# Expert products of five chunks computed inside the graph stages, gates applied afterwards

**Profiler page.** One profiled execution on the slowest core, in us unless ns is written; L12 is line 12 of the kernel. 1 busy time (PEld: TensorE's weight loads), 2 busy tenths in 40 slices (PEclk: granted clock), 3 DMA queues, 4 the chain that ended last, 5 costly groups with the idle time before them and its releaser, 6 DMA issues. The chain is left out here.

```text
span 3020.9 us, 38590 instructions
## 1 busy us (share of the span) xinstructions
PE 2570.4 (85%) x13932; PEld 1147.6 (38%) x13932; DVE 1882.3 (62%) x3031; ACT 1381.2 (46%) x1549; POOL 277.0 (9%) x264
## 2 busy tenths in 40 slices
PE   6895999999999999998769997887465344999999
PEld 3663222222222222222435554555255122444444
DVE  2654888888888888885479975464487345222222
ACT  1333999999999999995011110231000001222221
POOL 1220000000000000000100002302221660000000
PEclk9997999999999999998979998998787676999999
DMA  1113000000100000001021100000100021011110
GB/s 44 51 49 105 8 8 8 8 8 8 49 22 8 15 8 8 8 1 60 1 98 42 42 14 1 3 3 2 8 4 4 5 60 30 21 21 38 24 21 14
DMA packets 60701, 70.28 MB, mean 23 GB/s; under 512 B 20490, under 2 KB 46734, under 8 KB 60046
## 3 DMA queue, kind: packets, MB, share of 16 engines
q1 hardware_dynamic: 55698, 67.19, 7.7%
q0 software_dynamic: 4864, 1.27, 0.8%
HBM read 51.09 MB, written 17.34 MB: 23 GB/s over the span
## 5 line engine op out<-in xcount | busy, mean ns | idle before, releaser
L621 ACT ACTIVATE program_residual<-attention_s_ps,attention_neg_bound 128x1024 f32<-128x1024 f32 x684 | 712.9, 1117 | 37.2 <-PE attention_s_ps L539 20.6
L539 PE MATMUL attention_s_ps<-attention_q_stack,k_stacks 128*128 128x512 f16 x2048 | 521.6, 383 | 32.2 <-DMA attention_q_stack<-qk_scratch 23.8
L621 ACT ACTIVATE attention_probs<-attention_s_ps,attention_neg_bound 128x1024 f32<-128x1024 f32 x340 | 357.0, 1117 | 18.5 <-PE attention_s_ps L539 10.2
L539 PEld LDWEIGHTS attention_s_ps<-attention_q_stack,k_stacks 128*128 128x128 f16 x2048 | 158.5, 98 | 515.0 <-ACT program_residual L621 241.7
L551 PE MATMUL attention_o_ps<-program_residual,v_all 128*32 128x512 f32 x2736 | 329.0, 598 | 0.0
L645 DVE TENSOR_TENSOR attention_quad_sums<-attention_half_sums 128x1024 f32<-128x1024 f32 x256 | 313.6, 1225 | 8.7
L2445 DVE TENSOR_TENSOR moe_gated_hidden<-moe_hidden,moe_gate_rows 128x512 f32<-128x512 f32 x128 | 87.8, 691 | 342.0 <-ACT moe_hidden L2431 328.7
L2411 PE MATMUL moe_hidden_ps<-graph_normed,experts_w_sb 128*128 x512 | 243.0, 600 | 8.2 <-SPq L45 5.3
L2403 PE MATMUL moe_y_ps<-moe_gated_hidden,experts_w_sb 128*128 128x512 f32 x512 | 238.8, 594 | 0.0
L638 DVE TENSOR_TENSOR attention_half_sums<-program_residual 128x1024 f32<-128x1024 f32 x172 | 204.3, 1219 | 50.4 <-ACT program_residual L621 50.4
L638 DVE TENSOR_TENSOR attention_half_sums<-attention_probs,program_residual 128x1024 f32<-128x1024 f32 x172 | 204.4, 1219 | 43.7 <-ACT program_residual L621 43.7
(11 more groups left out here) (412 smaller groups left out, 3069.2 us busy)
## 6 DMA issues: line engine op xcount, KB each, us to landing
k_stacks<-qk_scratch SPq DMA_DIRECT2D x64, 128.0 KB, 2.9
attention_q_stack<-qk_scratch SPq DMA_DIRECT2D x64, 128.0 KB, 2.9
expert_raw<-in_edges SPq DMA_DIRECT2D x16, 512.0 KB, 5.1
moe_gate_rows<-gates_scratch SPq DMA_DIRECT2D x8, 1024.0 KB, 9.3
qkv_x_in<-in_x SPq DMA_DIRECT2D x8, 512.0 KB, 4.4
qk_scratch<-qkv_k_parts SPq DMA_DIRECT2D x32, 128.0 KB, 2.0
program_residual<-in_x SPq DMA_DIRECT2D x1, 4096.0 KB, 13.0
keys_scratch<-expert_key_chunk SPq DMA_DIRECT2D x8, 512.0 KB, 3.0
```

The costliest lines, as they stand in the source:

```text
L539: mm = nc.tensor.matmul(s_ps[:, n % AHEAD, i], kst[:, j, t * P:(t + 1) * P], qst[:, G % 2, j], start=True, stop=True)
L621: nc.scalar.activation(slot(n), s_ps[:, n % AHEAD], ACT.Exp, bias=nbias[:, h:h + 1], scale=1.0 / (QS * KS)).then_inc(exp_done, 1)
```

**Timings so far.**

| what | value |
|---|---|
| time, median of 3 | 3022.2 us (3021.59 to 3031.34) |
| profiled execution's own time | 3022.65 us |
| its span | 3020.9 us, mean granted clock 0.924 |
| busy over the span | PE 85%, DVE 62%, ACT 46%, POOL 9% |
| chain that ended last | PE, lines 2411 and 2403, from 2552 us |
| gate rows loaded for a chunk | 9.3 us from issue to landing |
| 4096 KB load of the residual | 13.0 us from issue to landing |
| DVE waiting for gathered rows, edge sums | 73.7 us in 6 waits, the longest 22.1 us |
| DVE copies of the transposed gates | 8, 676 ns each |
| ACT table load | 1283 ns |

**Task.**

```python
e_max = segment_max(e, dst)                  # edge maximum
ee = exp(e - e_max[dst])
denom = segment_sum(ee, dst)                 # edge sums
agg = segment_sum(h[src] * (ee / denom[dst]), dst) + b_gat
scores = layernorm(agg).reshape(M, HEADS, NUM_EXPERTS).mean(1)
topk_s, topk_i = top_k(scores, 2)
w = softmax(topk_s)
out = 0
for ei in range(4):
    g = where(topk_i == ei, w, 0.0).sum(-1)
    hh = gelu(x @ W1[ei] + b1[ei])           # 256 -> 512
    out = out + g[..., None] * (hh @ W2[ei] + b2[ei])
```

**Modification.** Every expert's output without its gate, tokens on partitions, is computed for chunks 0 to 4 ahead of the last stage and kept: 20 pairs of chunk and expert, 9 in the edge maximum (6 in the first two turns, 3 in the turns after them, which repeat the same three when there are more), 9 in the edge sums in the same way, 2 in the gate stage. The last stage computes chunks 5 to 7 in the same form, weighs all eight on DVE, and turns them back with products against the identity. The experts' weights are loaded in the node-features stage. The gates' transposes, their store and their loads are gone. In the edge maximum the PSUM tiles of the destination rows and of the scatter have half their size. The loop count's floor is 3 instead of 2.

```diff
+++ node_features_stage, sync
             sp.dma_start(wg[:], a["wgat"].rearrange("(k p) o -> p k o", p=P)).then_inc(loaded, 16)
+            experts.load(sp, a)
             sp.dma_start(att[:, 0], a["att_src"]...).then_inc(loaded, 16)
+++ edge_max_stage, tensor
+            def products(run, i, at, places):
+                for k in run.share(at, places):
+                    run.product(pe, k, i)
+            def edges(n, b, run, i, at, places):
+                for c in range(2, TURN):
+                    pe.wait_ge(masked, TURN * n + c)
+                    a_rows(n, b, c)
+                    products(run, i, at + c - 2, places)
+                for c in range(TURN):
+                    pe.wait_ge(rows_ready, TURN * n + c + 2)
+                    pe.wait_ge(merged, TURN * n + c + 1)
+                    nc.tensor.matmul(s_ps[:], ohlo[:, c % 2], rhs[:, c % 2]...)
+                    dst_row(n + 1, 1 - b, c)
+                    products(run, i, at + TURN - 2 + c, places)
...
+            for n in range(2 * SURE):
+                edges(n, n % 2, sure, None, PLACES * n, 2 * SURE * PLACES)
+            with pe.Fori(SURE, turns) as i:
                 for b in range(2):
+                    edges(2 * i + b, b, later, i, PLACES * b, 2 * PLACES)
+++ edge_sum_stage, tensor
+                for p in range(AHEAD):
+                    products(run, i, at + p, places)
+                for c in range(TURN):
+                    pe.wait_ge(rows_ready, TURN * n + c + 2)
...
+                    products(run, i, at + AHEAD + c, places)
+++ edge_sum_stage, scalar
+                nc.scalar.activation(ee[:, b], z[:], ACT.Exp).then_inc(e_ready, 1)
+                for p in range(PLACES):
+                    for k in run.share(at + p, places):
+                        run.answer(act, k, i)
+++ gate_stage
-                    mm = nc.tensor.transpose(t_ps[:, n % 2, j], gates[:, 4 * n + j], ident[:])
-                dve.tensor_copy(gT[:, n * CH:(n + 1) * CH], t_ps[:, n % 2]...).then_inc(t_done, 1)
-            sp.dma_start(gates_dram, gT[:]).then_inc(stored, 16)
+            for at in range(4):
+                for k in run.share(at, 4):
+                    run.product(pe, k)
+++ ExpertRun.product (PE)
+        if is_hidden:
+            if u >= 2:
+                pe.wait_ge(self.hidden_done, base + u - 1)
+            for c in range(KC):
+                mm = nc.tensor.matmul(x.h_ps[:, u % 2], x.w1[:, e, c, f * P:(f + 1) * P],
+                                      x.xn[:, c, n * CH:(n + 1) * CH], start=c == 0, stop=c == KC - 1)
+            mm.then_inc(self.hidden_ready, 1)
+            return
+        pe.wait_ge(self.hidden_done, base + u + 1)
...
+        for j in range(x.TOKENS):
+            mm = nc.tensor.matmul(x.y_ps[:, j], x.hid[:, u % 4, j * P:(j + 1) * P], x.w2[:, e, f],
+                                  start=f == 0 and j % 2 == 0, stop=f == 3, skip_group_check=True)
+        mm.then_inc(self.y_ready, 1)
+++ ExpertRun.answer (ACT)
+            nc.scalar.activation(x.hid[:, u % 4], x.h_ps[:, u % 2], ACT.Gelu, bias=x.b1[:, e, f:f + 1])\
+                .then_inc(self.hidden_done, 1)
+            return
+        if f == 3:
+            act.wait_ge(self.y_ready, base + u + 1)
+            nc.scalar.activation(x.kept(n, e), x.y_ps[:], ACT.Copy).then_inc(self.y_kept, 1)
+++ gated_sum_stage, tensor
+                if f == 0 and u:
+                    pe.wait_ge(taken, u // 4)
+                for j in range(TOKENS):
+                    mm = nc.tensor.matmul(x.y_ps[:, j], x.hid[:, u % 4, j * P:(j + 1) * P], x.w2[:, e, f], ...)
+            def turn(n):
...
+                for o in range(KC):
+                    for j in range(TOKENS):
+                        mm = nc.tensor.matmul(o_ps[:, t % 2, o, j * P:(j + 1) * P], src[:, j, o * P:(o + 1) * P], ident[:], ...)
+++ gated_sum_stage, vector
+            def weigh(dst, rows, n, e, first=False):
+                for j in range(TOKENS):
+                    g = gates[:, n * TOKENS + j, e:e + 1]
...
+                        ins = dve.scalar_tensor_tensor(dst[:, j], rows[j], g, dst[:, j], ALU.mult, ALU.add)
...
+            for p in range(PAIRS):
+                take(p)
+                if p % 2 == 0 and 1 <= p // 2 <= KEPT:
+                    add(p // 2 - 1)
+                if p % 4 == 0 and p:
+                    add(KEPT + p // 4 - 1)
+                if p % 2 == 0 and p // 2 < KEPT:
+                    keep(p // 2)
+                if p % 4 == 1 and p // 4 + 1 < NCH - KEPT:
+                    open_fresh(p // 4 + 1)
```

More of the change, by code:

```diff
@@ L968 @@
 TURN = 8
+SURE = 2
 GATHER_SEMS = 4
@@ new lines, in edges @@
+            def edges(n, b, run, i, at, places):
[6 more added lines that the diff above has]
+                    pe.wait_ge(merged, TURN * n + c + 1)
+                    nc.tensor.matmul(s_ps[:], ohlo[:, c % 2], rhs[:, c % 2].rearrange("p t h -> p (t h)"),
+                                     start=True, stop=True, skip_group_check=True).then_inc(scattered, 1)
+                    dst_row(n + 1, 1 - b, c)
+                    products(run, i, at + TURN - 2 + c, places)
+                for c in range(2):
+                    pe.wait_ge(masked, TURN * (n + 1) + c)
+                    a_rows(n + 1, 1 - b, c)
+                    products(run, i, at + 2 * TURN - 2 + c, places)
@@ L1880, in _, with copy_rows, edges @@
-            copy_rows(0, 0)
-            with act.Fori(0, turns) as i:
+            turns = act.value_load(plan[0:1, 3:4], min_val=SURE + 1, max_val=EC // TURN // 2)
+            def copy_rows(n, b, g):
+                half = slice(g * TURN // 2, (g + 1) * TURN // 2)
+                act.wait_ge(d_ready, 2 * n + g + 2)
+                nc.scalar.activation(dbc[:, b, half], d_ps[:], ACT.Copy).then_inc(d_done, 1)
+            def edges(n, b, run, i, at, places):
+                for p in range(PLACES):
+                    if p == TURN - 2 + TURN // 2 - 1:
+                        act.wait_ge(masked, TURN * n + 1)
+                        act.sem_inc(passed, 1)
+                        copy_rows(n + 1, 1 - b, 0)
+                    if p == 2 * TURN - 3:
+                        copy_rows(n + 1, 1 - b, 1)
+                    for k in run.share(at + p, places):
+                        run.answer(act, k, i)
@@ L1882, in _ @@
+            for g in range(2):
+                copy_rows(0, 0, g)
+            for n in range(2 * SURE):
+                edges(n, n % 2, sure, None, PLACES * n, 2 * SURE * PLACES)
+            with act.Fori(SURE, turns) as i:
                 for b in range(2):
[L1883 to L1886, removed]
+                    edges(2 * i + b, b, later, i, PLACES * b, 2 * PLACES)
@@ L2129, in _ @@
         def _(pe):
-            turns = pe.value_load(plan[0:1, 3:4], min_val=2, max_val=EC // TURN // 2)
+            turns = pe.value_load(plan[0:1, 3:4], min_val=SURE + 1, max_val=EC // TURN // 2)
             pe.wait_ge(ready, 2)
@@ L2135, in _, with products, edges @@
             pe.wait_ge(opened, 2)
-            with pe.Fori(0, turns) as i:
-                for b in range(2):
[L2138 to L2145, removed]
+            def products(run, i, at, places):
+                for k in run.share(at, places):
+                    run.product(pe, k, i)
+            def edges(n, run, i, at, places):
+                for p in range(AHEAD):
+                    products(run, i, at + p, places)
+                for c in range(TURN):
+                    pe.wait_ge(rows_ready, TURN * n + c + 2)
+                    for h in range(2):
+                        mm = nc.tensor.matmul(s_ps[:, h, 0:HALF], ohlo[:, c % 2],
+                                              rhs[:, c % 2, h * NT // 2:(h + 1) * NT // 2].rearrange("p t f -> p (t f)"),
+                                              start=False, stop=False, skip_group_check=True)
+                    mm.then_inc(summed, 1)
+                    products(run, i, at + AHEAD + c, places)
+            for n in range(2 * SURE):
+                edges(n, sure, None, PLACES * n, 2 * SURE * PLACES)
+            with pe.Fori(SURE, turns) as i:
+                for b in range(2):
+                    edges(2 * i + b, later, i, PLACES * b, 2 * PLACES)
             for h in range(2):
@@ L2151, in _, with edges @@
         def _(act):
-            turns = act.value_load(plan[0:1, 3:4], min_val=2, max_val=EC // TURN // 2)
-            with act.Fori(0, turns) as i:
+            turns = act.value_load(plan[0:1, 3:4], min_val=SURE + 1, max_val=EC // TURN // 2)
+            def edges(n, b, before, run, i, at, places):
+                act.wait_ge(x_ready, n + 2)
+                act.wait_ge(msg_ready, before + 1)
+                nc.scalar.activation(ee[:, b], z[:], ACT.Exp).then_inc(e_ready, 1)
+                for p in range(PLACES):
+                    for k in run.share(at + p, places):
+                        run.answer(act, k, i)
+            for n in range(2 * SURE):
```

(190 more changed lines are left out.)

156 lines of the change are left out of this document (48 added, 108 removed).

**Outcome.** Faster: a run takes 5.0% less time than it did.

The changed kernel takes 2871.1 us (2868.0 to 2880.9, 4 runs) against 3021.9 us on the same chip: ratio 0.950, 95% interval 0.947 to 0.953. Its profiled span is 2866.3 us at mean granted clock 0.943.

The account below looks back on a forecast made before the run. TensorE, never idle in the last stage, was taken as the bound there, and as the new limit in the edge maximum. 3022 - 252 - 12 + 58 + 33 + 12 = 2861 us, stated as 2864 us, range 2815 to 2925 us.

Parts of the forecast that it names:

- The last stage: Last stage: 48 steps, turning products, DVE stalls, start and tail come to near 217 us, 252 us saved.
- The 165 us for three chunks: Last stage: the 48 TensorE steps left there, two hidden and two output products each, take 165 us.
- the 19 us: Last stage: 64 added turning products cost 19 us, from 200 such 128-column products that took 58.2 us.
- the stalls by DVE's bursts: Last stage: weighing a kept chunk, 14 to 15 us on DVE, stalls TensorE some 5 us, five times, 25 us.
- The edge maximum: Edge maximum: 1.5 pairs per group make TensorE the limit at 34 us, 55 to 60 us lost over six groups.
- The edge sums: Edge sums: TensorE takes 29 us per group with pairs, part hidden behind the gathers, 30 to 35 us lost.
- six equal groups: Edge sums: every group was priced alike, 29 us with the pairs against 23.5 us before.
- The load of the weights: Node stage: loading the weights ahead of the attention vectors costs about 12 us.
- The gate stage: Gate stage: loses transposes, store and reload of gates but waits behind expert work on ACT, 12 us saved.
- The way to a slower kernel: Edge stages: waits between small and large products keep the clock low, 18 pairs cost 27.5 us each; slower 0.05.
- The 3190 us: Whole kernel: the time it ends near if the edge stages' clock stays at its lower level.

**Why the prediction was right in sign and size, and where its terms missed.**

The main cause of the measured outcome is placement. The kernel before ran every expert product in a last stage where TensorE was busy 461.5 of 468.9 us, after edge and gate stages where it was busy 63, 42 and 17% of the time. The change moved 20 of 32 pairs of chunk and expert, 20 x 13.7 us = 274 us of TensorE, into those stages. With the new form but no pair moved the kernel took 3048.2 us, slower than the 3018.9 us of the kernel before on the same chip; with the pairs moved it took 2871.1 us. Between those two kernels the last stage fell from 475.9 to 201.0 us, 274.9 us, and the edge maximum, the edge sums and the gate stage grew by 51.8, 34.4 and 9.9 us. So 65% of the moved time was absorbed, 179 us, and the form cost 24 us: 19.3 in the edge maximum, 11.1 up to it (the load of the weights) and 7.0 in the last stage, less 1.9 in the edge sums and 11.5 in the gates. 24 - 179 = -155 us is the difference of the spans.

The forecast was 2864 us in a range of 2815 to 2925 us. Term by term:

- The last stage was forecast at 217 us, 252 us saved; it took 201.0 us, 267.8 saved. The 165 us for three chunks stand: a step of two hidden products and the output products of their tile took 3.45 us, 48 of them 166 us. Turning one chunk back took 1.78 us, 14 us for eight, and not the 19 us that came from products timed at a lower granted clock. The term that was mis-sized is the stalls by DVE's bursts, forecast at 25 us: TensorE waited 10.2 us for the output accumulator. Without the bias rows, which halve a burst, that wait was 0.6 us and the stage 10.6 us shorter, so the mechanism was right. A burst takes 13.0 us, less than the 14 to 15 us forecast, and TensorE goes on with hidden products in it.
- The edge maximum was forecast at 55 to 60 us lost, with groups of 24.5 us before and TensorE as the new limit at 34 us a group. TensorE's own time was right: 206.9 us in six groups, 34.5 us each. But the stage took 228.3 us, 71 us more than before. From one group's start to the next it was 26.0 us before and 37.0 us after, and from the last start to the stage's end 27.1 and 43.1 us. The step that failed was to take TensorE's busy time as the group's length. TensorE is still idle for 21.4 us in the stage, 15.6 of them in six waits, one in each group, for DVE's first one-hot rows after the spreading products. The smaller scatter tile, which the prediction put at nothing without a word, is the second thing left out. Without any expert product one tile cost 16.7 us against two, because each scatter then waits until DVE has merged the one before; with the pairs TensorE's own waits for that merge come to 3.0 us.
- The edge sums were forecast at 30 to 35 us lost; it was 32.5 us, partly by luck. From one group's start to the next it was 29.6 us, near the 29 us forecast, but 26.2 us before and not 23.5, so five such distances grew by only 16.9 us. The other 15.7 us came after the last start (17.6 us before, 33.3 us after), where six equal groups had put 5.5 us.
- The load of the weights was forecast at 12 us. From the stage's first load to the edge maximum it cost 14.1 us (75.4 against 61.3 us; the stage began 3.0 us earlier in the changed kernel's profile, which leaves the 11.1 us of the table). With the weights loaded behind the keys of the count, DVE's wait for these fell from 17.0 to 3.3 us and the stretch to 61.7 us. Some 10 us of that wait came from the keys being issued later, SyncE being held 8.4 us by the issue of the experts' 8 KB of biases, and 3.3 us from a slower landing, 5.1 us behind the 4 MB against 1.8 us. The Trainium skill, DMA: Bandwidth & Descriptors, section "Queues, rings and completion order", says that each DMA engine consumes the descriptors of a ring in their order; the slower landing of the keys agrees with it.
- The gate stage was forecast to save 12 us; it saved 1.5. The transposes, the store and the reload were worth 11.5 us (25.8 us without pairs, 37.2 before). The forecast named the wait behind expert work on ScalarE, yet its 12 us are what the removed work alone is worth. The step that failed was to give that wait and the stage's two pairs no price: they added 9.9 us. DVE waited 5.4 us for the exponential on ScalarE, which stood behind three Gelu operations of the pairs and a table load of 1.28 us, and the last stage began 5.4 us after DVE had its gates, behind the last products. Halving the TensorE work of the pairs took only 2 us off, so here the order on ScalarE is the likelier cause; it was not tried alone.
- The way to a slower kernel, edge stages at half clock, did not come. With the pairs the granted clock there rose from 0.84 and 0.68 to 0.96 and 0.94. The 3190 us named for it came without its sum: 18 pairs at twice 13.7 us add 247 us to the forecast, 3111 us, and only with the stages' own products at half clock too does it go beyond.

So the total, 7 us from the forecast, owes much to misses that cancel: 13 and 10 us too little cost in the edge maximum and the gates, 16 us too little gain in the last stage.

Three things stay open. How much of the single scatter tile's 16.7 us is still paid when the pairs run too was not measured: with the pairs all eight PSUM banks are in use. TensorE's waits for the merge, 3.0 us, suggest that it is little. Both tiles in one bank, unordered, was not tried on the chip either. The Trainium skill, PSUM — Partial Sum Buffer, section "PSUM bank collisions raise a hardware error", says that two engines may not use one bank and the same 32 partitions at once, whichever columns they touch; no run here shows it. Nor was a product placed into the 2.6 us that TensorE waits in each group before its first scatter. And both kernels without early pairs entered the edge maximum 6 and 16 us later than the changed one, with a granted clock of 0.88 against 0.91 from 1500 to 2000 us, in code that no edit touches; its cause was not looked for.

**What to carry to other kernels.**

Work that depends on less than its stage does can fill the idle time of an engine that another engine holds up, but price it by the busy time of the target stage after the move, by engine: here the first half of the products in one stage cost 16 us and the second 36 us. The stage is longer than that busy time by the handoffs in which the filled engine still waits, 15.6 us here. Count what makes room for the work too: without the pairs the PSUM bank given up cost that stage 16.7 us. And put a large early load behind the small ones that the stage waits for; that alone was worth 13 us.

**What the runs showed of the hardware that was not expected.**

Added work made the old work cheaper. In the edge maximum the 9 pairs hold 9 x 13.7 = 123 us of TensorE at full clock, yet its busy time grew by only 107.5 us: the spreading products took 58.2 us before (295 ns each, at a granted clock of 0.84) and 52.1 us after (279 ns, at 0.96), the scatter products 28.6 and 20.4 us. The rows of the changed kernel, busy and mean ns:

```profile
L1851 PE MATMUL emax_a_rows_ps<-program_ident,emax_columns 128*128 128x128 f32 x400 | 52.1, 279 | 0.7 <-DVE emax_masked L1969 0.7
L1872 PE MATMUL emax_scatter_ps<-emax_hi_rows,emax_lo_rows 128*128 128x128 f32 x96 | 20.4, 295 | 18.6 <-DVE emax_lo_rows L1984 15.6 <-DVE graph_table L1918 3.0
```

Without pairs the clock is lower and the same products take longer. With one scatter tile, at a granted clock of 0.77:

```profile
L1851 PE MATMUL emax_a_rows_ps<-program_ident,emax_columns 128*128 128x128 f32 x400 | 61.4, 307 | 25.4 <-DVE emax_masked L1969 25.4
L1872 PE MATMUL emax_scatter_ps<-emax_hi_rows,emax_lo_rows 128*128 128x128 f32 x96 | 35.0, 466 | 31.1 <-DVE emax_lo_rows L1984 28.9 <-DVE graph_table L1918 0.7
```

With two scatter tiles, at 0.82:

```profile
L1851 PE MATMUL emax_a_rows_ps<-program_ident,emax_columns 128*128 128x128 f32 x400 | 62.6, 314 | 24.0 <-DVE emax_masked L1969 24.0
L1872 PE MATMUL emax_scatter_ps<-emax_hi_rows,emax_lo_rows 128*128 128x128 f32 x96 | 26.9, 374 | 30.1 <-DVE emax_lo_rows L1984 30.1
```

So the single tile made the scatter products 8.1 us longer and left the spreading products as they were. Its price goes with longer scatter products and a lower clock; which of the two brings the other is not shown.
